# One row transfer per graph instead of blocks of four and pairs, in a two-layer graph attention kernel

## What was changed

Rows are loaded one graph at a time, one per step, 11 steps ahead of use, each slot of the ring with a semaphore of its own; they are stored one graph at a time, one per step, each slot of `y` with a semaphore of its own. The ring stays at 24 graphs, and `y` at 4. The first eight graphs are loaded before the steps begin; before, it was the first twelve. The adjacency loads and the transposes stay as they are.

```diff
@@ -33,7 +33,7 @@
 
 SCALES = [HD**-0.5 / WSCALE**2, D**-0.5 / WSCALE**2]
 
-LOAD, STAT, ROOT, TURN, SPLIT = 12, 9, 6, 5, 4
+LOAD, STAT, ROOT, TURN, SPLIT = 11, 9, 6, 5, 4
 SCORE, EXP, LOW, ATTEND, LATE, STORE = 4, 5, 6, 7, 8, 9
 W_Q, W_K, W_V, W_O = range(4)
 DMA = 16
@@ -121,8 +121,7 @@
         s_rows = sem("s_rows")
         s_qk_bias = sem("s_qk_bias")
 
-        s_x0 = [sem(f"s_x0{n}") for n in range(BG)]
-        s_x = [sem(f"s_x{n}") for n in range(BLOCKS_IN)]
+        s_x = [sem(f"s_x{n}") for n in range(BLOCKS_IN * BG)]
         s_stats = sem("s_stats")
         s_mean = sem("s_mean")
         s_neg = sem("s_neg")
@@ -173,7 +172,7 @@
         s_last = sem("s_last")
         s_out = sem("s_out")
 
-        s_store = [sem("s_store0"), sem("s_store1")]
+        s_store = [sem(f"s_store{n}") for n in range(RING)]
 
         def weight(layer, which, part, kt):
             return w16[:, 3 * layer + which, part, kt, :]
@@ -210,29 +209,19 @@
 
         @block.sync
         def _(sp):
-            def load_first_rows(k):
-
-                sp.dma_start(rows_of(k), x[k]).then_inc(s_x0[k], DMA)
-
-            def load_rows(b):
-
-                at = BG * b % GRAPHS
-                if b >= BLOCKS_IN:
-
-                    before = BG * (b - BLOCKS_IN + 1)
-                    if layer_of(before - 1) == 0:
-                        sp.wait_ge(s_sum, before)
-                    else:
-                        sp.wait_ge(s_out, before - GRAPHS)
+            def load_rows(k):
+
+                layer, at = layer_of(k), k % GRAPHS
+                if k >= BLOCKS_IN * BG:
+
+                    before = k - BLOCKS_IN * BG
+                    sp.wait_ge(s_out if layer_of(before) else s_sum, before % GRAPHS + 1)
                     sp.nop(nofuse=True)
-                if layer_of(BG * b) == 1:
-
-                    for n in range(2):
-                        sp.wait_ge(s_store[n], DMA * (at // BG + 1))
-                        sp.nop(nofuse=True)
-                sp.dma_start(xin[:, b % BLOCKS_IN, :, :],
-                             rows_in[layer_of(BG * b)][at:at + BG].rearrange("g n m -> n g m")) \
-                    .then_inc(s_x[b % BLOCKS_IN], DMA)
+                if layer == 1:
+
+                    sp.wait_ge(s_store[at % RING], DMA * (at // RING + 1))
+                    sp.nop(nofuse=True)
+                sp.dma_start(rows_of(k), rows_in[layer][at]).then_inc(s_x[k % (BLOCKS_IN * BG)], DMA)
 
             def load_adj(b):
                 at = BG * b % GRAPHS
@@ -256,10 +245,9 @@
             def store(k):
 
                 layer, at = layer_of(k), k % GRAPHS
-                sp.wait_ge(s_out if layer else s_sum, at + 2)
+                sp.wait_ge(s_out if layer else s_sum, at + 1)
                 sp.nop(nofuse=True)
-                sp.dma_start(rows_out[layer][at:at + 2].rearrange("g n m -> n g m"), y[:, k % RING:k % RING + 2, :]) \
-                    .then_inc(s_store[k // 2 % 2], DMA)
+                sp.dma_start(rows_out[layer][at], y[:, k % RING, :]).then_inc(s_store[k % RING], DMA)
 
             def turn_probs(k, part, first, last):
 
@@ -274,10 +262,10 @@
                 sp.dma_start_transpose(probsT[:, k % 2, part], probs[:, k % 2, part].rearrange("p h k -> p (h k)")) \
                     .then_inc(s_probsT[k % 2], DMA)
 
-            load_first_rows(0)
+            load_rows(0)
             load_weight(0)
             for k in range(1, BG):
-                load_first_rows(k)
+                load_rows(k)
             load_weight(1)
             load_weight(2)
             sp.dma_start(beta_col[:, :], beta.unsqueeze(0).to_broadcast([P, 1])).then_inc(s_small, DMA)
@@ -287,28 +275,28 @@
             for dst, src in ((rows32[:, 0, :], v_bias), (v_row[:, :], v1_bias), (o_row[:, :], o_bias)):
                 sp.dma_start(dst, src.unsqueeze(0).to_broadcast([P, D])).then_inc(s_small, DMA)
             load_adj(0)
-            load_rows(1)
+            for k in range(BG, 2 * BG):
+                load_rows(k)
             load_weight(3)
-            load_rows(2)
             load_adj(1)
             for n in range(RING, len(weights)):
                 load_weight(n)
 
             def step(t):
-                if (t + LOAD) % BG == 0 and t >= 0 and layer_of(t + LOAD) is not None:
-                    load_rows((t + LOAD) // BG)
+                if t + LOAD >= 2 * BG and layer_of(t + LOAD) is not None:
+                    load_rows(t + LOAD)
                 if t % BG == 0 and BG <= t and layer_of(t + BG) is not None:
                     load_adj(t // BG + 1)
-                if t % 2 == 0 and layer_of(t - STORE - 1) is not None:
-                    store(t - STORE - 1)
+                if layer_of(t - STORE) is not None:
+                    store(t - STORE)
                 if layer_of(t - LOW) is not None:
                     turn_probs(t - LOW, 1, s_lo_first, s_lo_last)
                 if layer_of(t - EXP) is not None:
                     turn_probs(t - EXP, 0, s_hi_first, s_hi_last)
 
             program(step)
-            for n in range(2):
-                sp.wait_ge(s_store[n], DMA * PASSES // 4)
+            for n in range(RING):
+                sp.wait_ge(s_store[n], DMA * PASSES // RING)
                 sp.nop(nofuse=True)
 
         @block.gpsimd
@@ -578,11 +566,7 @@
 
             def statistics(k):
 
-                if k < BG:
-                    dve.wait_ge(s_x0[k], DMA)
-                elif k % BG == 0:
-                    b = k // BG
-                    dve.wait_ge(s_x[b % BLOCKS_IN], DMA * (b // BLOCKS_IN + (b % BLOCKS_IN > 0)))
+                dve.wait_ge(s_x[k % (BLOCKS_IN * BG)], DMA * (k // (BLOCKS_IN * BG) + 1))
                 nc.vector.bn_stats(stats[:, k % 2, :], rows_of(k)).then_inc(s_stats, 1)
 
             def aggregate(k):
@@ -690,7 +674,7 @@
                     dve.wait_ge(s_recip, k + 1)
                     if k >= RING:
 
-                        dve.wait_ge(s_store[k // 2 % 2], DMA * (k // RING))
+                        dve.wait_ge(s_store[k % RING], DMA * (k // RING))
                     dst, ready = y[:, k % RING, :], s_y
                 nc.vector.tensor_tensor(heads(dst), heads(ps_o[:, 0:HEADS * VW])[:, :, 0:HD],
                                         recip[:, :].unsqueeze(2).to_broadcast([P, HEADS, HD]), ALU.mult) \
```

## The computation

```python
h = jnp.maximum(_layernorm(x), 0.0)
x = x + L0(h, adj, Wq, bq, Wk, bk, Wv, bv, beta)
h = jnp.maximum(_layernorm(x), 0.0)
x = x + L1(h, adj, adj, Wq, Wk, Wv, bv, Wo, bo)

# L0: q, k, v = heads of h @ W + b
scores = einsum('bhqd,bhkd->bhqk', q, k) / sqrt(32) + beta * adj
scores = where(adj > 0, scores, -9e15)
out = softmax(scores) @ v
# L1: q, k, v = heads of h @ W.T (+ bv for v)
scores = einsum('bqhd,bkhd->bhqk', q, k) * 384**-0.5 + (adj + adj)
out = (softmax(scores) @ v) @ Wo.T + bo
```

## The kernel as it stood

| what | before |
|---|---|
| median of 3 runs | 1099.31 us (1090.91 to 1102.75) |
| the profiled execution's own time | 1095.23 us |
| its span in the profile | 1093.5 us |
| granted TensorE clock, mean | 0.96 of full speed |
| busy: TensorE / GpSimd / ScalarE / VectorE | 90% / 80% / 80% / 79% |
| share of the 16 DMA engines that the kernel's queue takes | 78.4% |
| chain that ended last, by engine | PE 43%, DMA 17%, POOL 17%, ACT 9%, issue 6%, SPq 4%, DVE 4% |
| layer 0, start of L890 in a step to its start in the next, no wait between | 406.50 to 413.04: 6.54 us |
| layer 1, the same | 839.42 to 847.59: 8.17 us |
| GpSimd's norm factors of four graphs (L332 to L341), once per four steps | 434.48 to 436.41: 1.9 us |

### Profiler output for the unedited kernel

How to read it: one execution, slowest core, us unless ns; L and a number is a source line. 1 busy time by engine, 2 the same in 40 slices (tenths; PEclk the granted TensorE clock), 3 DMA queues, 4 the chain that set the end, 5 groups by cost and what they waited for, 6 DMA issues and landing times.

```text
span 1093.5 us, 38356 instructions
## 1 busy us (share of the span) xinstructions
PE 985.4 (90%) x13888; PEld 653.5 (60%) x13888; DVE 865.6 (79%) x4435; ACT 875.8 (80%) x1865; POOL 879.0 (80%) x905
## 2 busy tenths in 40 slices
PE   1799888899899899899989999999999999999966
PEld 0456555666656566566556666666666666676643
DVE  4679777877788788788768888888888878888762
ACT  3479888898888789789878888888888878888762
POOL 1148788787888789888989999898899878998982
PEclk9999999999999899899989999999999999999975
DMA  8129898877889999878778889779978779776673
GB/s 272 65 51 174 171 180 157 166 154 157 156 168 174 177 175 182 174 158 175 156 124 155 170 159 157 126 147 166 170 142 163 135 131 171 118 140 128 123 132 95
DMA packets 457021, 166.60 MB, mean 152 GB/s; under 512 B 404609, under 2 KB 456833, under 8 KB 456833
## 3 DMA queue, kind: packets, MB, share of 16 engines
q1 hardware_dynamic: 456832, 164.15, 78.4%
HBM read 38.28 MB, written 25.17 MB: 58 GB/s over the span
## 4 chain that ended last, share of the span: by engine, by line
PE 43%; DMA 17%; POOL 17%; ACT 9%; issue 6%; SPq 4%; DVE 4%; POOLq 0%; DVEq 0%; ACTq 0%
DMA probsT<-probs 16%; PE ps_qk L824 16%; PE ps_v L824 14%; PE ps_o L890 5%; PE ps_turn L815 5%; POOL probs L367 4%; POOL probs L361 4%; ACT scores L502 4%; POOL scores L348 4%; PE ps_s L874 3%; SPq L274 2%; POOL y L373 2%; POOL rstd L337 2%; ACT qk L492 1%; ACT scores L509 1%
## 5 line engine op out<-in xcount | busy, mean ns | idle before, releaser
L645 DVE CUSTOM_DVE_ANT_0 scores<-ps_s,bias 128x128 f32<-128x128 f32 x1536 | 343.0, 286 | 1.3 <-issue 0.8
L824 PE MATMUL ps_qk<-hT,w 128*128 128x512 f16 x1152 | 271.7, 381 | 0.0
L502 ACT ACTIVATE scores<-scores,log_top 128x128 f32<-128x128 f32 x768 | 237.2, 391 | 1.1 <-POOL log_top L355 0.7
L367 POOL TENSOR_TENSOR probs<-scores,probs 128x768 f16<-128x768 f32 x128 | 210.7, 1646 | 27.4 <-ACT probs L517 22.2
L824 PE MATMUL ps_v<-w,hT 128*128 128x384 f16 x1152 | 222.0, 341 | 0.0
L361 POOL TENSOR_TENSOR probs<-scores,probs 128x768 f16<-128x768 f32 x128 | 211.0, 1649 | 5.5
L348 POOL TENSOR_TENSOR scores<-scores,top 128x768 f32<-128x768 f32 x128 | 188.3, 1471 | 19.3 <-DVE top L645 19.3
L824 PEld LDWEIGHTS ps_qk<-hT,w 128*128 128x128 f16 x1152 | 113.7, 99 | 124.9 <-issue 4.5
L890 PE MATMUL ps_o<-vals,probsT 128*128 128x33 f16 x4608 | 138.7, 179 | 50.6 <-DMA probsT<-probs 50.5
L890 PEld LDWEIGHTS ps_o<-vals,probsT 128*128 128x128 f16 x4608 | 131.4, 97 | 61.8 <-DMA probsT<-probs 55.8
L824 PEld LDWEIGHTS ps_v<-w,hT 128*128 128x128 f16 x1152 | 117.5, 102 | 73.6 <-issue 14.0
(11 more groups left out here) (63 smaller groups left out, 1426.7 us busy)
## 6 DMA issues: line engine op xcount, KB each, us to landing
x<-y SPq DMA_DIRECT2D x32, 384.0 KB, 4.3
xin<-x SPq DMA_DIRECT2D x16, 768.0 KB, 5.7
out_dram<-y SPq DMA_DIRECT2D x32, 384.0 KB, 4.8
xin<-in_x_dram SPq DMA_DIRECT2D x15, 768.0 KB, 6.4
adj_in<-in_adj_dram SPq DMA_DIRECT2D x32, 256.0 KB, 6.0
probsT<-probs SPq DMA_TRANSPOSE x256, 4.0
scores<-in_L_gnn_Wq_dram SPq DMA_DIRECT2D x2, 576.0 KB, 6.5
scores<-in_L_gnn_Wk_dram SPq DMA_DIRECT2D x2, 576.0 KB, 6.8
```

What stands on the lines that cost most here:

```text
L367: nc.gpsimd.tensor_tensor(probs[:, k % 2, 1, SHIFTED:HEADS], scores[:, k % RING, SHIFTED:HEADS], probs[:, k % 2, 0, SHIFTED:HEADS], ALU.su ...
L502: ins = nc.scalar.activation(t, t, ACT.Exp, bias=log_top[:, k % RING, j:j + 1])
L645: ins = nc.vector.tensor_tensor_reduce(scores[:, k % RING, h, :], ps_s[:, j, P * u:P * (u + 1)], bias[:, k // BG % 2, k % BG, :], SCALES[l ...
L824: ins = nc.tensor.matmul(dst, stationary(a, t), moving(b, t), start=(row is None and t == 0 and n == 0), stop=(t == KT - 1 and n == 2))
```

## Timing with the edit

Change in run time: -5.7%.

The changed kernel takes 1035.82 us (median of 4 runs, 1033.43 to 1037.22) against 1099.65 us before in the same comparison: a ratio of 0.9433, 95% interval 0.9384 to 0.9482. The gain is 64 us where 27 us were forecast.

The account below looks back on a forecast made before the run. The prediction took TensorE to bound the kernel, held up mid-span by waits for transposed probabilities. Its sum was 1099 - 24 (layer 0) - 8 (layer 1) + 5 (transfers, start) = 1072 us, 8 times in 10 between 1052 and 1100 us.

Parts of the forecast that it names:

- One thing holds TensorE up: late transposes, in the rhythm of the row load: Mid-span, TensorE waits only for transposed probabilities, 50.5 us in 22 waits, about every four steps, like the 768 KB row load.
- The cause is the amount ahead of the transposes in one step: Adjacency-load step falls from 768 + 256 + 384 KB to 640 KB, so most of the waits should go.
- Floor of 26.2 us for four graphs in layer 0: Layer 0: four undelayed TensorE steps take 26.2 us, GpSimd's four steps plus norm factors 26.0 us; no block goes lower.
- A gain of up to 1.5 us per block of four, 24 us in layer 0: Layer 0: a block of four graphs falls from 27.70 us towards 26.2 us, in each of 16 blocks.
- 8 us in layer 1: Layer 1, with 8.17 us per step and fewer waits, was put at a gain of 8 us.
- 5 us lost to 157 more transfers and a later start: Issuing some 157 more transfers and loading graph 8 later at the start costs 5 us.
- The rival: a copy of each kind in every step uses up the slack, 0.6 us in each of 128 steps: Transposes lose slack everywhere; TensorE waits 77 us instead of 50.5, about 1126 us; slower by over 1% had chance 0.14.

## Review

### Why the gain was forecast right in direction and too small

The main cause of the outcome is that the change spreads the copies over the steps. Before, every fourth step put 1408 KB of copies on the one queue ahead of the transposes that TensorE needs next; now no step has more than 640 KB. TensorE's wait for the transposed probabilities fell from 50.5 to 6.7 us, and with the idling went most of the half-clock stretches behind it, in which TensorE's granted clock was 0.50.

- *One thing holds TensorE up: late transposes, in the rhythm of the row load.* Right as to the waits: in both layers every such wait of the kernel before stands in the same one of four passes. But it was not the one thing: the slower clock behind the waits came on top.
- *The cause is the amount ahead of the transposes in one step.* Right, and shown: with single loads, but four of them issued together in the old step, the kernel took 1077.54 us against 1035.82 us for the change. With the loads spread and the stores left in pairs it was 1042.49 us, with the stores alone changed 1075.83 us, and with the block load unchanged but issued one step later 1037.51 us (this last run also moved the load to another step of the four, where the transposes may have other slack). At the same 1216 KB in the fullest step, four single loads (1077.54 us) and one load of four (1075.83 us, the stores alone changed) took about the same time, so the number and size of the transfers hardly matter. Whether the queue or the 16 DMA engines that all transfers share make the transposes late is not shown. On the queue's order the Trainium skill, "DMA: Bandwidth & Descriptors", section "Two DMAs through the same engine are not ordered", states that within one queue of one DMA engine descriptors start in order. The trace fits that, without showing single descriptors: a transpose behind three copies of 1408 KB landed 8.08 us after its issue began, one behind 640 KB after 4.37 us.
- *Floor of 26.2 us for four graphs in layer 0.* Right: four passes without a wait took 26.17 us in the changed kernel (297.05 to 323.22 us).
- *A gain of up to 1.5 us per block of four, 24 us in layer 0.* This is the step that failed: the term was too small by half. It set the floor of 26.2 us against one block of 27.70 us. The mean block of layer 0 was 482.7 / 16 = 30.2 us before and 432.0 / 16 = 27.0 us after, 3.2 us less, so the gain was 50.7 us. The block that was read had the shortest wait of the layer (1.46 us) and was one of four without a half-clock stretch behind the wait; eleven of the 15 blocks with a wait had one, most with a wait of some 3 us and then a step of about 8.0 us in place of 6.54. The waits alone spoke against 1.5 us per block: of the 50.5 us that the prediction itself names, 44.6 us lie in the 16 blocks up to 560 us, 2.8 us in each:

```profile
PE ps_o L890 <- DMA probsT<-probs: 44.6, 15, 5.7
```

- *The clock had no term in the sum.* The page showed a mean granted clock of 0.96, and it is 0.981 after the change. In layer 0 the half-clock stretches fell from 47.8 us (11 stretches) to 10.2 us (three). The eleven steps behind them took 7.87 to 9.07 us in place of 6.38 to 6.54, together 18.9 us more; the two such steps of the changed kernel before the second layer took 2.9 us more. So the clock gave back about 16 us. That idling causes the stretches is shown: with 60 useless products in place of the idling, and the transposes as late as ever (landing 7.94 us after issue in the median of that step, 7.87 us before), one stretch was left and the kernel took 1084.65 us instead of 1097.83 us. The Trainium skill, "TensorE: Matmul & The Clock Gate", section "What's actually happening", says that how busy TensorE has been sets its clock, with levels of 1.2 and 2.4 GHz; the trace agrees, with 1.00 ahead of a 2.99 us wait and 0.50 behind it.
- *8 us in layer 1.* Right in size: 514.1 to 506.9 us, 7.2 us. The waits there fell from 5.9 us to none, and the one half-clock stretch between 560 and 990 us, behind a wait of 1.55 us, is gone.
- *5 us lost to 157 more transfers and a later start.* No loss was seen: the first attend product starts at 82.50 us, before at 82.62 us.
- *The rival: a copy of each kind in every step uses up the slack, 0.6 us in each of 128 steps.* It did not happen: eight waits, 6.7 us in all.

In layer 0, waits (44.6 to 6.7 us up to 560 us, 37.9 us) and clock (about 16 us) make 54 us, 3 us more than the 50.7 us measured. Most of the difference is two waits of the changed kernel in the step of pass 60 that the kernel before does not have there, 1.50 us with no releaser in the trace and 0.93 us for VectorE. In the step of pass 64 it has two more, 1.05 and 2.45 us, against one of 0.72 us before. With them the change of layers gained nothing: the six steps from pass 60 took 50.6 us before and 51.4 us after, though the longest wait for a transpose (5.65 us) had stood there. Why these other waits appear stays open.

### What to carry to other kernels

Where latency-critical transfers share a queue with bulk copies, count the KB ahead of them in the fullest step, not the average; moving a bulk copy by one step can be worth as much as cutting it up. Size a periodic wait by the mean period of the whole stage against an undisturbed period, not by one example. And where TensorE waits at a regular beat, look at the granted clock right behind the wait and add what it costs.

### What the hardware showed that was not expected

The granted clock fell to half behind short waits in the middle of dense work: behind a wait of 2.99 us it was 0.50 for 3.4 us, which cost 1.4 us more. The length of the wait alone does not decide it: behind one of 2.48 us, ending at 399.95 us in the kernel before, the step kept its 6.55 us, while behind one of 1.91 us, ending at 308.32 us, the clock was 0.50 (309.80 to 313.10 us) and the step took 8.22 us. And useless work can pay: 60 products that nobody reads, 2.72 us in each block of layer 0, made the kernel 13 us faster (ratio 0.9888).
